# Attention in steps of four heads in four row groups, with the division by the row sums moved behind the value product

**Profile.** The page is one execution under the profiler, slowest core; times in us unless marked ns, Lnnn a source line. Parts: engine busy times, 40 slices in busy tenths (PEclk is TensorE's granted clock), DMA queues, the critical chain, the costliest instruction groups (busy, mean ns, idle before and its releaser), DMA issues.

```text
span 6065.1 us, 74390 instructions
## 1 busy us (share of the span) xinstructions
PE 5150.6 (85%) x22856; PEld 3475.0 (57%) x22856; DVE 5575.6 (92%) x6086; ACT 3813.9 (63%) x9604; POOL 25.4 (0%) x23
## 2 busy tenths in 40 slices
PE   4788888888888888888888889888888888888888
PEld 3555555555555555555555556565556655565554
DVE  7999999999999999999999999999999999999962
ACT  3466666566666566666566676666676667666654
POOL 1000000000000000000000000000000000000000
PEclk8899889888989898888899999898999999999986
DMA  2112112112112112112112112112112112112100
GB/s 84 62 57 64 52 47 67 59 44 66 53 44 66 59 44 66 53 44 66 59 44 66 53 44 66 59 44 65 53 46 67 51 52 65 40 59 66 40 24 2
DMA packets 56938, 327.99 MB, mean 54 GB/s; under 512 B 13245, under 2 KB 15741, under 8 KB 23626
## 3 DMA queue, kind: packets, MB, share of 16 engines
q1 hardware_dynamic: 56490, 322.53, 16.8%
HBM read 313.52 MB, written 8.98 MB: 53 GB/s over the span
## 4 chain that ended last, share of the span: by engine, by line
DVE 41%; PE 28%; issue 23%; ACT 6%; DVEq 1%; ACTq 0%; DMA 0%; POOL 0%; POOLq 0%
DVE hs L990 14%; PE y_ps L433 6%; DVE hs L973 5%; DVE hs L994 4%; DVE neg_max L1099 4%; PE f_ps L546 4%; PE f_ps L597 3%; DVE xc L1053 3%; PE f_ps L608 3%; PE f_ps L512 3%; PE f_ps L503 2%; PE f_ps L558 2%; DVE hid L1109 2%; ACT hid L822 2%; PE a_ps L471 1%
## 5 line engine op out<-in xcount | busy, mean ns | idle before, releaser
L990 DVE TENSOR_TENSOR_SCAN hs<-decay,hs 128x2192 f32<-128x2192 f32 x384 | 1811.1, 4716 | 9.0 <-DVE decay L980 2.2
L433 PE MATMUL y_ps<-hs,ident 128*128 128x274 f32 x5376 | 1643.9, 440 | 80.2 <-DVE hs L998 29.8
L749 ACT ACTIVATE decay<-dt,inner_s 128x273 f32<-128x273 f32 x3072 | 1382.3, 515 | 71.3 <-issue 35.5
L433 PEld LDWEIGHTS y_ps<-hs,ident 128*128 128x128 f32 x5376 | 1091.8, 212 | 407.7 <-issue 113.7
L973 DVE TENSOR_TENSOR hs<-b_rows,dtu 128x2192 f32<-128x2192 f32 x384 | 935.3, 2436 | 63.1 <-PE y_ps L433 38.6
L546 PE MATMUL f_ps<-qk 64*92 64x274 f32 x2304 | 712.0, 448 | 294.2 <-ACT hid L822 275.7
L994 DVE TENSOR_TENSOR hs<-hs,c_rows 128x2192 f32<-128x2192 f32 x384 | 934.7, 2434 | 3.4
L822 ACT ACTIVATE hid<-f_ps,neg_max 92x274 f32<-92x274 f32 x1152 | 543.0, 478 | 357.1 <-DVE neg_max L1099 357.0
L546 PEld LDWEIGHTS f_ps<-qk 64*92 64x92 f32 x2304 | 339.7, 172 | 609.9 <-ACT hid L822 414.4
L839 ACT ACTIVATE hid<-f_ps 92x273 f32<-92x273 f32 (+1 forms) x1152 | 418.1, 394 | 430.3 <-PE f_ps L558 427.3
L558 PE MATMUL f_ps<-ident,hid 92*92 92x92 f32 x3456 | 479.5, 272 | 106.5 <-DVE hid L1109 68.7
(11 more groups left out here) (133 smaller groups left out, 5903.9 us busy)
## 6 DMA issues: line engine op xcount, KB each, us to landing
b_rows<-bc_rows SPq DMA_DIRECT2D x128, 1096.0 KB, 5.6
c_rows<-bc_rows SPq DMA_DIRECT2D x128, 1096.0 KB, 5.6
xp<-in_patches SPq DMA_DIRECT2D x32, 588.0 KB, 7.6
out<-h SPq DMA_DIRECT2D x32, 205.5 KB, 2.1
bc_rows<-bc_s SPq DMA_DIRECT2D x64, 34.2 KB, 1.5
h<-in_txt SPq DMA_DIRECT2D x32, 57.8 KB, 2.3
w_in_s<-in_w_in SPq DMA_DIRECT2D x1, 1152.0 KB
fc_s<-in_fc SPq DMA_DIRECT2D x2, 576.0 KB
```

Of the source, the lines that this page charges most:

```text
L433: mm = pe.matmul(y_ps[:, 0:T], ident[:, :], hs[q % 2][:, n, :], start=(q % 2 == 0 and n == 0), stop=(q % 2 == 1 and n == end - 1))
L749: e = act.activation(decay[half][:, n, t], dt[d][:, u, t], ACT.Exp, scale=inner_s[:, d, u, s:s + 1])
L990: dve.tensor_tensor_scan(i, a, i, 0.0, ALU.mult, ALU.add).then_inc(scan_done, 1)
```

**Timings so far.**

| | value |
|---|---|
| span of the profiled execution | 6065.1 us (median of the timed runs 6067.06 us) |
| VectorE (DVE) busy | 5575.6 us, 92% |
| TensorE (PE) busy | 5150.6 us, 85% |
| ScalarE (ACT) busy | 3813.9 us, 63% |
| chain that ended last | DVE 41%, PE 28%, issue 23%, ACT 6% |
| waits of VectorE, longest in total | 98.0 us for the norm's factor (cen L1020, from ACT L762), 61.7 us for the MLP (res L1114), 50.1 us for scores (neg_max L1099), 49.4 us for state sums (yg L1007) |
| the three pieces of a scan unit on VectorE | 2436 ns (L973), 4716 ns (L990), 2434 ns (L994), x384 each |
| the exponentials of the decays on ScalarE | 515 ns each (L749), x3072 |
| transposes on TensorE (L558) | 479.5 us busy, x3456 |

**Computes.**

```python
h   = tokens(x, txt)                        # 32 x 274 x 192
xn  = layernorm(h)
r   = xn + mamba_fwd(xn) + mamba_bwd(xn)     # scan over 274 tokens, 16 states, 384 channels, both ways
h2  = h + layernorm(r) * ln_g + ln_b
y   = layernorm(h2)                          # the outer norm
z   = layernorm(y) * g + b                   # the inner norm, of what the outer norm gave
q, k, v = heads(z @ w_qkv)                   # 12 heads of 16 channels
a   = softmax(q @ k.T * 16 ** -0.5)          # 274 x 274 for each head
y   = y + (a @ v) @ w_proj + b_proj
y   = y + mlp(layernorm(y))                  # 192 -> 768 -> gelu -> 192
out = h2 + y
```

**Change tried.** Attention goes by 9 steps of an image instead of 12 heads of three tiles. A step is four heads (one group) times one tile of queries: four score products with 32 rows each in the four row groups of TensorE, into four banks; one reduction of all four banks on VectorE; four exponentials; twelve transposes into the same four banks; and one copy of all of them. A step's scores wait for the copy of the step before it. Q is copied once and not twice with alternate heads set to zero.

The probabilities stay undivided. V has 16 columns of ones behind each head's 16 channels, so the value product also gives the row sums; a product with `sum_pick` spreads them over the rows of their head, ScalarE turns them into 1/sum by Ln and Exp, and VectorE multiplies once for each group.

The inner norm is derived: the variance of what the outer norm gives follows from the outer variance, so the third centring product, its squares and its variance product are gone, and both factors are made from the same bank. The scratch piece is out on all engines.

```diff
-        q_scale = sb("q_scale", [128, 2])
+        sum_pick = sb("sum_pick", [128, 128])
         eps_c = sb("eps_c", [128, 1])
+        eps2_c = sb("eps2_c", [128, 1])
...
-        qk = sb("qk", [128, 3, T])
-        v_s = sb("v_s", [QT, 3, C + HD])
+        qk = sb("qk", [128, 2, T])
+        v_s = sb("v_s", [QT, 3, HEADS * 2 * HD])
 
         hid = sb("hid", [128, 3 * HC, T])
         prob_t = hid[0:QT, 0:12, :].rearrange("p (r k) t -> p r k t", r=4)
-        prob = [hid[0:QT, 12 + 3 * i:15 + 3 * i, :] for i in range(2)]
-        neg_max = sb("neg_max", [QT, 2, 3])
-        row_sum = sb("row_sum", [QT, 2, 3])
-        row_inv = sb("row_inv", [QT, 2, 3])
+        prob = hid[0:QT, 12:16, :]
+        neg_max = sb("neg_max", [QT, 4])
...
-        CENTRE_GAPS = (5, 7, 9, 32)
-        VAR_GAPS = (6, 8, 10, 33)
-        QK_GAPS = (11, 17, 22)
-        V_GAP = 12
-        SCORE_GAPS = [13 + hd + hd // 4 for hd in range(HEADS)]
-        TURN_GAPS = [gap + 2 for gap in SCORE_GAPS]
-        AV_GAPS = (19, 24, 29)
+        CENTRE_GAPS = (5, 7, 32)
+        VAR_GAPS = (6, 8, 33)
+        QK0_GAP = 9
+        V_GAPS = (10, 11, 12)
+        STEPS = 3 * GROUPS
+        SCORE_GAPS = [10 + 2 * s for s in range(STEPS)]
+        TURN_GAPS = [gap + 1 for gap in SCORE_GAPS]
+        Q_GAPS, K_GAPS = (14, 20), (15, 21)
+        AV_GAPS = (16, 22, 28)
+        SUM_GAPS = (17, 23, 28)
+        INV_GAPS = (18, 24, 28)
+        NORM_GAPS = (18, 24, 29)
...
-            def qk_mms(f, g):
+            def qk_mm_one(f, g, s, bank):
                 if g == 0:
                     pe.wait_ge(f_aff, at(f, 2, 1))
+                elif s == 0:
+                    pe.wait_ge(v_copied, at(f, 3, 3))
+                    wait(pe, o_norm, at(f, GROUPS, g - 1))
                 else:
-                    pe.wait_ge(pexp, at(f, 3 * HEADS, 12 * g))
-                for s in range(2):
-                    for i in range(2):
-                        mm = pe.matmul(f_ps[:, s, 0:T], w_qk_s[:, i, s, g * 128:(g + 1) * 128], cen[:, i, :],
-                                       start=(i == 0), stop=(i == 1))
-                    mm.then_inc(qk_mm, 1)
-
-            def v_mms(f):
-                for t in range(3):
-                    for i in range(2):
-                        mm = pe.matmul(f_ps[0:QT, 2 + t, 0:C + HD], cen[:, i, QS[t]:QS[t] + QT], w_v_s[:, i, :],
-                                       start=(i == 0), stop=(i == 1))
-                    mm.then_inc(v_mm, 1)
-
-            def scores(f, hd):
-                g, rows = hd // 4, slice(64 * (hd % 4 // 2), 64 * (hd % 4 // 2) + 64)
-                pe.wait_ge(qk_copied, at(f, 3 * GROUPS, 3 * g + 3))
-                if hd == 0:
-                    pe.wait_ge(v_copied, at(f, 3, 3))
-                for t in range(3):
-                    if hd > 0:
-                        pe.wait_ge(pexp, at(f, 3 * HEADS, 3 * hd - 2 + t))
-                    pe.matmul(f_ps[0:QT, t, 0:T], qk[rows, hd % 2, QS[t]:QS[t] + QT], qk[rows, 2, :],
+                    pe.wait_ge(qk_copied, at(f, 2 * GROUPS, 2 * g + 1))
+                for i in range(2):
+                    mm = pe.matmul(f_ps[:, bank, 0:T], w_qk_s[:, i, s, g * 128:(g + 1) * 128], cen[:, i, :],
+                                   start=(i == 0), stop=(i == 1))
+                mm.then_inc(qk_mm, 1)
+
+            def v_mms(f, t):
+                if t > 0:
+                    pe.wait_ge(v_copied, at(f, 3, t))
+                for i in range(2):
+                    mm = pe.matmul(f_ps[0:QT, 4, 0:C], cen[:, i, QS[t]:QS[t] + QT], w_v_s[:, i, 0:C],
+                                   start=(i == 0), stop=(i == 1))
+                mm.then_inc(v_mm, 1)
+
+
+            def scores(f, s):
+                g, t = s // 3, s % 3
+                pe.wait_ge(qk_copied, at(f, 2 * GROUPS, 2 * g + 2))
+                if s > 0:
+                    pe.wait_ge(pt_copied, at(f, STEPS, s))
+                for r in range(4):
+                    rows = slice(32 * r, 32 * r + 32)
+                    pe.matmul(f_ps[0:QT, r, 0:T], qk[rows, 0, QS[t]:QS[t] + QT], qk[rows, 1, :],
                               start=True, stop=True).then_inc(sc_mm, 1)
 
-            def turn(f, hd, lo, hi):
-                pe.wait_ge(p_norm if lo == 0 else p_norm_last, at(f, HEADS, hd + 1))
-                for t in range(lo, hi):
-                    n = 3 * hd + t
-                    if n >= 2:
-                        pe.wait_ge(pt_copied, at(f, 3 * HEADS, n - 1))
-                    if n in (12, 24):
-                        pe.wait_ge(av_copied, at(f, GROUPS, n // 12))
+            def turn(f, s):
+                for r in range(4):
+                    pe.wait_ge(pexp, at(f, 4 * STEPS, 4 * s + r + 1))
                     for k in range(3):
-                        mm = pe.transpose(f_ps[0:QT, 3 + n % 2, k * QT:(k + 1) * QT],
-                                          prob[hd % 2][:, t, QS[k]:QS[k] + QT], ident[0:QT, 0:QT])
+                        mm = pe.transpose(f_ps[0:QT, r, k * QT:(k + 1) * QT],
+                                          prob[:, r, QS[k]:QS[k] + QT], ident[0:QT, 0:QT])
                     mm.then_inc(pt_mm, 1)
 
             def av(f, g):
-                pe.wait_ge(pt_copied, at(f, 3 * HEADS, 12 * g + 12))
+                pe.wait_ge(pt_copied, at(f, STEPS, 3 * g + 3))
+                if g < GROUPS - 1:
+                    pe.wait_ge(qk_copied, at(f, 2 * GROUPS, 2 * g + 4))
+                else:
+                    pe.wait_ge(o_norm, at(f, GROUPS, g))
                 for k in range(3):
                     for r in range(4):
                         hd = 4 * g + r
-                        mm = pe.matmul(f_ps[32 * r:32 * r + 32, 3, 0:T], v_s[:, k, hd * HD:hd * HD + 2 * HD],
+                        mm = pe.matmul(f_ps[32 * r:32 * r + 32, 4, 0:T], v_s[:, k, hd * 2 * HD:(hd + 1) * 2 * HD],
                                        prob_t[:, r, k, :], start=(k == 0), stop=(k == 2),
                                        skip_group_check=True)
                 mm.then_inc(av_mm, 1)
 
+
+            def spread_sums(f, g):
+                pe.wait_ge(av_copied, at(f, GROUPS, g + 1))
+                pe.matmul(f_ps[:, 4, 0:T], sum_pick[:, :], o_s[:, g, :], start=True, stop=True).then_inc(osum_mm, 1)
...
+            def rstd_twice(f):
+
+                act.wait_ge(f_var, at(f, 3, 2))
+                act.activation(rstd_f[:, :], f_ps[0:CH, 2, 0:T], ACT.Ln, bias=eps_c[0:CH, 0:1]).then_inc(f_ln, 1)
+                act.activation(rstd_n, f_ps[0:CH, 2, 0:T], ACT.Ln, bias=eps2_c[0:CH, 0:1], scale=1.0 + EPS)\
+                    .then_inc(f_ln, 1)
+                act.wait_ge(f_ln, at(f, 4, 2))
+                act.activation(rstd_f[:, :], rstd_f[:, :], ACT.Exp, scale=-0.5).then_inc(f_rstd, 1)
+                act.wait_ge(f_ln, at(f, 4, 3))
+                act.activation(rstd_n, rstd_n, ACT.Exp, scale=-0.5).then_inc(f_rstd, 1)
...
-            def softmax_exp(f, hd):
-                wait(act, pt_mm, at(f, 3 * HEADS, 3 * hd - 3))
-                for t in range(3):
-                    act.wait_ge(nmx_done, at(f, 3 * HEADS, 3 * hd + t + 1))
-                    act.activation(prob[hd % 2][:, t, :], f_ps[0:QT, t, 0:T], ACT.Exp, scale=-1.0,
-                                   bias=neg_max[:, hd % 2, t:t + 1], accum_out=row_sum[:, hd % 2, t:t + 1])\
-                        .then_inc(pexp, 1)
-
-            def normalise_last(f, hd):
-
-                act.wait_ge(inv_done, at(f, HEADS, hd + 1))
-                act.activation(prob[hd % 2][:, 2, :], prob[hd % 2][:, 2, :], ACT.Copy,
-                               scale=row_inv[:, hd % 2, 2:3]).then_inc(p_norm_last, 1)
...
+            def v_copy(f, t):
+                act.wait_ge(v_mm, at(f, 3, t + 1))
+                if t == 0:
+                    wait(act, av_mm, at(f, GROUPS, 0))
+                act.activation(v_s[:, t, :].rearrange("p (h c) -> p h c", c=2 * HD)[:, :, 0:HD],
+                               f_ps[0:QT, 4, 0:C].rearrange("p (h c) -> p h c", c=HD), ACT.Copy,
+                               scale=v_mask[:, t:t + 1]).then_inc(v_copied, 1)
+
+            def softmax_exp(f, s):
+                act.wait_ge(nmx_done, at(f, STEPS, s + 1))
+                wait(act, pt_mm, at(f, 4 * STEPS, 4 * s))
+                for r in range(4):
+                    act.activation(prob[:, r, :], f_ps[0:QT, r, 0:T], ACT.Exp, scale=-1.0,
+                                   bias=neg_max[:, r:r + 1]).then_inc(pexp, 1)
+
+            def turn_copy(f, s):
+                g, t = s // 3, s % 3
+                if t == 0:
+                    wait(act, av_mm, at(f, GROUPS, g))
+                act.wait_ge(pt_mm, at(f, 4 * STEPS, 4 * s + 4))
+                new = min(t, 1)
+                act.activation(prob_t[:, :, :, QS[t] + new:QS[t] + QT],
+                               f_ps[0:QT, 0:4, 0:3 * QT].rearrange("p r (k t) -> p r k t", k=3)[:, :, :, new:],
+                               ACT.Copy).then_inc(pt_copied, 1)
 
```

(143 more changed lines are left out.)

79 lines of the change are left out of this document (8 added, 71 removed).

**Estimate beforehand.** VectorE, busy 92% of the span in fixed order and nearly gapless through attention, was taken to bound the kernel. Terms: 6067 - 325 (work leaving) - 25 (opening) - 25 (norm chain) + 80 (new stalls) = 5772 us, range 5670 to 5890.

**After the run.** Faster: a run takes 2.4% less time than it did.

The changed kernel takes 5923.6 us (median of 4 runs, 5918.2 to 5927.2) against 6068.5 us before: ratio 0.9761, with a 95% interval of 0.9747 to 0.9775. It is 145 us faster, half of the 295 us that were forecast. All times here are medians of executions in the fast state; one of the ten of the last experiment took 12508.2 us, at a mean granted clock of 0.457, and is left out.

A forecast was written before the change was run, and what follows sets the result against it.

The forecast's parts named there:

- the right side: Whole kernel: faster than before, chance 0.93, against 0.02 for within 0.2% and 0.05 for slower.
- The work that leaves VectorE: Attention on VectorE: division gone 304 us, maxima 64 us less, 96 added products 43 us; net 325 us off.
- The single prices: VectorE in attention: 1.30 us for a maxima reduction of 1096 columns, about 0.45 us for a product of 274 columns.
- The opening: Kernel start: VectorE's first real work, at 49.0 us behind the scratch, comes earlier; 25 us off, as weights must still arrive.
- The dropped norm chain: Inner norm: dropping its chain saves part of VectorE's 98 us of waits for the norm's factor, 25 us.
- The ring of one step and the chain of the row sums: Attention: about three of nine steps can stall VectorE 1 us or more, row sums may add; 80 us in all.
- The ring's parts as listed: Attention step after the maxima: exponentials 1.9 us, transposes 0.4, copy 1.1, scores 1.1, decay exponentials 1.5; given as 4.5 to 6.5.
- The step that failed: TensorE and ScalarE, whole kernel: their lost work only shortens waits; no time of its own in the sum.

The follow-up runs named there:

- the last experiment: Seven unread products put into TensorE's order in gap 31 of the kernel before the change: 6081.6 us, ratio 1.0022.

**Why the prediction had the right side and half the size.**

The change made the kernel 145 us faster because VectorE, which bounds it, has 316 us less work: no division of the probabilities (304 us in its two groups), a cheaper form of the maxima (437.7 to 370.4 us), and no scratch at the opening. It did not make it 295 us faster because VectorE rested 167 us longer. The main cause of that is TensorE at half its clock: with useless products put into four of its rests the changed kernel took 5767.7 us in place of 5923.6, and VectorE's rest fell from 656.8 to 518.7 us, against 489.5 us before the change. That takes back 138 of the 167 us.

- **The work that leaves VectorE** (forecast 325 us, beside the opening): about 283 us. The busy time fell by 316.0 us, of which some 33 us are scratch pieces. The single prices held: 1286 ns for a reduction of 1096 columns, 431 ns for a group's division. Busy times of groups were added up, and instructions of VectorE that follow each other overlap: the maxima, the reciprocal and two divisions of a head had 1.92 us of busy time, but the next piece started 1.80 us after the first. For 384 heads that makes an estimate of 46 us, about what is missing.
- **The opening** (forecast 25 us): 23.2 us, from 48.96 to 25.75 us for the first real work. Right.
- **The dropped norm chain** (forecast 25 us): nothing. The waits for the norm's factor sum to 105.4 us after and 98.0 before. Laid on the 36 gaps of an image (a gap is one piece of a scan on VectorE and the small pieces behind it), 77.6 us of those before stand in gaps 6 and 33, at the norms behind the mixer and ahead of the MLP, and nearly all the rest behind the last scan; the inner norm, which the change derives, had no wait to save beside the scans. A total over four norms was read as if each had a share.
- **The ring of one step and the chain of the row sums** (forecast together 80 us, from stalls in about three of nine steps): 83 us. The waits for scores grew by 42 us (50.1 to 92.0), and 41.2 us of waits for inverted sums are new. The size is luck. Inside the image loop the waits for scores stand in the first step of each of the three groups (23.0, 2.0 and 10.0 us) and in no other; the first of them has no step of its image before it, so at most 12 us there can be the ring. With four of TensorE's rests filled the 23.0 us went to 1.3, and the 31.7 us of the inverted sums inside the loop to 12.0: most of these waits were the clock's, too. The ring's parts as listed add up to 4.5 to 6.0 us, not 6.5.
- **The step that failed: "TensorE and ScalarE lose work as well, but that only shortens waits."** It lengthened waits, and for the largest of them the sum had no term. TensorE rested longer, in stretches of 2.2 to 4.7 us, for inputs, exponentials and the residual, and behind each of four such rests the granted clock was 0.50 to 0.56 in the image that was looked at (0.51 to 0.62 over all). The products there took up to twice their time (0.46 us apart and not 0.23), and what stood behind them in TensorE's order came late, the state sums of the scans too (the products that add up what the scans give). VectorE's waits for these grew by 93 us: 78 in gaps 18 and 32, behind such rests, 25 behind the loop's head (last section), less 10 elsewhere. In gaps 10, 18, 29 and 32 all waits of VectorE summed to 1.0, 0.4, 0.2 and 10.8 us before, to 23.0, 39.1, 31.7 and 49.8 after, and to 1.3, 10.1, 12.0 and 1.7 with the four rests filled. The prediction took the durations of the trace before for products whose clock would be another one. The Trainium skill ("TensorE: Matmul & The Clock Gate", Part 1) says of this clock that "the default state is throttled, and activity releases the throttle"; the trace agrees, with a clock of 0.50 behind rests and of 1.00 in the same gaps of that image once the rests were filled.

The kernel before had the low clock as well (its mean was 0.894, after 0.883), but VectorE waited little for it: 12 us in those four gaps against 144 after. That its own work covered the slow products is argued from these waits. The direct test does not isolate it: with seven unread products ahead of the centring product of the MLP's norm the kernel before took 6081.6 us against 6067.1, but there they outlasted TensorE's rest (3.40 us in 1.8) and made the centring product late, though the clock behind it rose to 1.00. In the changed kernel, where the rest is 3.9 us, the same seven products took 66 us off. The other three rests were not filled in the kernel before.

Two other reasons were weighed. TensorE's order: with the transposes put behind the state sums the changed kernel took 5895.1 us, 28 us less, as the scan's wait for sums halved and the wait for scores grew by 43 us. The row sums: with them left out it took 5854.8 us, but their 41 us of waits went over into 38 us more for state sums. And leaving the division out of the kernel before, with the old ring, took off 102 us, though VectorE shed 247 us there; so a loss of about half also comes without the single buffer. Whether the clock is the reason in that kernel too is open.

With the rests filled the time comes to 5767.7 us, next to the 5772 us of the forecast. That is no proof of its sum: several of its terms were off, and they cancel. The filling also took the wait for the norm's factor ahead of the MLP below what it was before the change (54.9 us against 64.0), so not all that it won back had been lost.

**What to carry to other kernels.**

When the engine that bounds a pipeline gets lighter, look at what the others do in the time that falls free. Here rests of TensorE of 2.2 to 4.7 us ahead of products on the path were followed by half the clock, so read the granted clock of the gaps where the path will run, over all images and not in one, and not its mean over the span. Cheap products that nobody reads, put into such rests, were worth 156 us of 5924 here; where they were longer than the rest (3.40 us in 1.8) the kernel became 14.5 us slower. And read a total of waits by place before counting a part of it as saved.

**What the runs showed that was not expected.**

- A small rise of the mean clock went with a large gain: with four rests filled the mean granted clock went from 0.883 to 0.929, and the time fell by 2.6%.
- Behind the branch at the head of the loop ScalarE stood still twice in the changed kernel, with no releaser in the profile. Its timeline in one image of the first half:

```profile
2336.79 0.94 ACT L736 ACTIVATE decay<-dt,inner_s 128x273 f32<-128x273 f32 x2 [2.44 <-issue]
2341.67 0.52 ACT L736 ACTIVATE decay<-dt,inner_s 128x273 f32<-128x273 f32 x1 [3.95 <-issue]
2342.20 1.28 ACT L857 ACT_TABLE_LOAD   x1
```

  The gelu behind it came late, and VectorE waited 4.2 us for state sums in gap 2 of every second image there. Summed over the images that wait was 18 us before, 43 us after, and 16 us with the row sums left out, where ScalarE stood still only once (2.97 us). It stayed, at 39 to 46 us, in the kernels that changed TensorE's instructions alone, and it came up (42 us) in the kernel before with the division left out. So some 25 us of the give-back seem to hang on where the loop's head falls in ScalarE's stream of instructions; that reason is argued from these cases, and it was not tried by itself.
